# A two-layer graph network: 30 groups of 31 sorted and 22 plain tiles for 34 groups of 31 and 16

## What was changed

The groups become 30 of 31 sorted and 22 plain tiles, with a last one of 22 plain tiles (1643 tiles with padding, 1645 before; 1612 hold edges both times). Plain tiles go in units of 12 and 10 instead of 8 and 8, and the window of destinations that a plain part may touch is 96 nodes instead of 72. GpSimd's waits on TensorE's scatter matmuls are gone from layer 0; in layer 1 the waits per pair of gathers stay, with a longer table. The first two of the six chunks of plain projections are put after halves 11 and 12 of the turn's gather matmuls, the other four stay at the turn's end. To make room, `pre` has one buffer instead of two, and several small tiles share memory.

```diff
-PLAIN = 16
+PLAIN = 22
-TILES = 1645
+TILES = 1643
-PLAIN_WINDOW = 72
+PLAIN_WINDOW = 96
+PLAIN_UNIT = 12
-PAIR_STEPS = (-4, -3, -3, -2, -2, -1, -1, 0)
-CHUNK_STEPS = (1, 1, 2, 2, 3, 3, 4, 4)
-PAIR_UNITS = (0, 0, 1, 2, 3, 4, 5, 6)
+PAIR_UNITS = (0, 0, 1, 1, 2, 3, 3, 4, 5, 5, 6)
+PLAIN_HALVES = (11, 12)
...
-            def fill_buckets(m, s, turn, paced=False):
+            def fill_buckets(m, s, turn):
...
                 for c in range(len(CHUNKS)):
                     pool.wait_ge(evacuated_n, evacuated(m, c))
-                    if paced:
-                        pool.wait_ge(dense_sems[0].scattered, after_step(m - AHEAD, CHUNK_STEPS[c]))
                     pool.sem_inc(released, 1)
                     scatter(m, s, c)
...
-                    for i in range(v * UNIT, v * UNIT + nt):
-                        if paced and layer == 0 and i % 2 == 0:
-                            pool.wait_ge(dense_sems[0].scattered, after_step(m, PAIR_STEPS[i // 2]))
-                            pool.sem_inc(released, 1)
-                        if paced and layer == 1 and i % 2 == 0:
+                    for i in range(v * PLAIN_UNIT, v * PLAIN_UNIT + nt):
+                        if paced and i % 2 == 0:
                             pool.wait_ge(dense_sems[1].gathered, units(m, PAIR_UNITS[i // 2]))
                             pool.sem_inc(released, 1)
...
-                    gather_plain(0, n, s, paced=True)
-                    fill_buckets(n * 2 + (s + AHEAD), 1 - s, n + (s + AHEAD) // 2, paced=True)
+                    gather_plain(0, n, s)
+                    fill_buckets(n * 2 + (s + AHEAD), 1 - s, n + (s + AHEAD) // 2)
...
+                    if layer == 0 and i in PLAIN_HALVES:
+                        c = PLAIN_HALVES.index(i)
+                        project_plain(m, c, more, (bank + c) % 2)
...
-                dve.wait_ge(d.relu_done, step + 1)
-                dve.tensor_tensor(pre[:, slot, 0:nt, :], rows[s][:, t:t + nt, :], plain_part[layer][s][:, t:t + nt, :],
+                dve.wait_ge(d.relu_done, step + 2)
+                dve.tensor_tensor(pre[:, 0:nt, :], rows[s][:, t:t + nt, :], plain_part[layer][s][:, t:t + nt, :],
```

More of the change, by code:

```diff
@@ L47 @@
 PLAIN_CHUNKS = [(t, min(CHUNK, PLAIN - t)) for t in range(0, PLAIN, CHUNK)]
+UNIT_CHUNKS = PLAIN_UNIT // CHUNK
 NPC = len(PLAIN_CHUNKS)
@@ L60 @@
 LOAD_PARTS = ((0, LOAD_UNITS * UNIT), (LOAD_UNITS * UNIT, NODE_COLS - LOAD_UNITS * UNIT))
-PLAIN_UNITS = [(t, min(UNIT, PLAIN - t)) for t in range(0, PLAIN, UNIT)]
+PLAIN_UNITS = [(t, min(PLAIN_UNIT, PLAIN - t)) for t in range(0, PLAIN, PLAIN_UNIT)]
 NV = len(PLAIN_UNITS)
@@ L116 @@
 assert NG == NU and GROUP == UNIT
-assert NK % 2 == 1 and NL % 2 == 0 and FIRST_LOADS % 2 == 0 and NPC == 2 * NV and NV == 2 and LAST_TILES > UNIT
+assert NK % 2 == 1 and NL % 2 == 0 and FIRST_LOADS % 2 == 0 and NPC == UNIT_CHUNKS * NV and NV == 2 and LAST_TILES > PLAIN_UNIT
 PARAMS = {}
@@ L189, in first_step @@
     return NU + m * NK
-def after_step(m, k):
-    return first_step(m) + (k + 2)
 def plain_chunks(m, c):
@@ L277, in build @@
         counted_cols = (BUCKET + 1) * RANK_COLS
-        match_cols = BUCKET * NODE_COLS // 2
-        ranking = sb("ranking", [P, counted_cols + match_cols + NB * BUCKET])
+        marks_cols = BUCKET * NODE_COLS // 2
+        ranking = sb("ranking", [P, counted_cols + marks_cols + NB * BUCKET])
         counted = ranking[:, 0:counted_cols].rearrange("p (t j) -> p t j", j=RANK_COLS)
-        col_match = ranking[:, counted_cols:counted_cols + match_cols].bitcast(BF16).rearrange("p (t j) -> p t j", j=NODE_COLS)
-        column = ranking[:, counted_cols + match_cols:]
+        col_match = ranking[:, counted_cols:counted_cols + marks_cols].bitcast(BF16).rearrange("p (t j) -> p t j", j=NODE_COLS)
+        column = ranking[:, counted_cols + marks_cols:]
         equal = sb("equal", [P, 480], BF16)
@@ L292, in build @@
         late = sb("late", [P, 1])
[L293 to L297, removed]
+        ln_sum, ln_mean, ln_var, ln_std, ln_inv = [
+            window[:, :, :].rearrange("p s w -> p (s w)")[0:NODE_P, i * NODE_COLS:(i + 1) * NODE_COLS] for i in range(5)]
         ext = sb("ext", [P, 2, NB + PARTS])
@@ L308, in build @@
         dst_b = sb("dst_b", [P, GENERAL], I32)
-        dst_parts = sb("dst_parts", [P, GENERAL, 4])
+        dst_parts = window[:, :, :].rearrange("p s w -> p (s w)")[:, 0:GENERAL * 4].rearrange("p (t i) -> p t i", i=4)
         nodes_cols = NODE_COLS * D
@@ L314, in build @@
         e_cols = NODE_COLS * HALF_ROW
-        arena = sb("arena", [P, 2 * e_cols + turned_cols + max(turned_cols, 2 * TILES)])
-        attr_cols = 2 * QUARTER * P
+        dense_cols = 2 * max(UNIT * WINDOW, PLAIN_UNIT * PLAIN_WINDOW) + 3 * PLAIN_UNIT * D + EARLY * P // 2
+        arena = sb("arena", [P, 2 * e_cols + max(dense_cols, turned_cols + max(turned_cols, 2 * TILES))])
+        attr_cols = (PLAIN_UNIT + max(QUARTER, PLAIN - PLAIN_UNIT)) * P
         stage_cols = len(CHUNKS) * CHUNK * ROW
@@ L337, in build @@
         dst_all = cols(arena, at + TILES, TILES).bitcast(I32)
-        attr_buf = cols(side, 0, attr_cols, KD).rearrange("k (s e) -> k s e", s=2)
+        attr_buf = [cols(side, 0, PLAIN_UNIT * P, KD), cols(side, PLAIN_UNIT * P, attr_cols - PLAIN_UNIT * P, KD)]
         stage = cols(side, attr_cols, stage_cols).rearrange("p (c t r) -> p c t r", t=CHUNK, r=ROW)
@@ L354, in build @@
         at = 2 * e_cols
[L355 to L360, removed]
+        match_cols = max(UNIT * WINDOW, PLAIN_UNIT * PLAIN_WINDOW)
+        dst_match = {width: [cols(arena, at + s * match_cols, tiles * width).rearrange("p (t w) -> p t w", w=width) for s in range(2)]
+                     for tiles, width in ((UNIT, WINDOW), (PLAIN_UNIT, PLAIN_WINDOW))}
+        at += 2 * match_cols
+        pre = cols(arena, at, PLAIN_UNIT * D).rearrange("p (t d) -> p t d", d=D)
+        at += PLAIN_UNIT * D
+        msg = cols(arena, at, 2 * PLAIN_UNIT * D).rearrange("p (s t d) -> p s t d", s=2, d=D)
+        at += 2 * PLAIN_UNIT * D
         src_early = [cols(arena, at, EARLY * P // 2).bitcast(BF16), src_rest[:, 0:EARLY * P]]
@@ L504, in load_attr @@
                 for rows_at, kd, attr in ((0, EDGE_DIM[0], attr0), (EDGE_DIM[0], EDGE_DIM[1], attr1)):
-                    sp.dma_start(attr_buf[rows_at:rows_at + kd, slot, 0:nt * P],
+                    sp.dma_start(attr_buf[slot][rows_at:rows_at + kd, 0:nt * P],
                                  attr[bass.ds(m, 1), :, at * P:(at + nt) * P].rearrange("a d e -> (a d) e"))\
@@ L521, in load @@
                 else:
-                    sp.wait_ge(plain_projected, (m - 1) * NPC + 2 * (q % 2 + 1))
+                    sp.wait_ge(plain_projected, (m - 1) * NPC + UNIT_CHUNKS * (q % 2 + 1))
                 sp.sem_inc(released, 1)
@@ L526, in load @@
                 else:
-                    load_attr(m, plain_at(m) + PLAIN_UNITS[q - NQ][0], UNIT, q % 2)
+                    load_attr(m, plain_at(m) + PLAIN_UNITS[q - NQ][0], PLAIN_UNITS[q - NQ][1], q % 2)
             def plain_at(m):
@@ L918, in evacuate_plain @@
                 act.wait_ge(plain_projected, m * NPC + (c + 1))
-                act.wait_ge(dense_sems[0].plain_used, plain_units(m - 1, c // 2))
+                act.wait_ge(dense_sems[0].plain_used, plain_units(m - 1, c // UNIT_CHUNKS))
                 act.wait_ge(plain_stored, m * 16 + 16)
@@ L978, in relu @@
                 act.wait_ge(d.scattered, step + 1)
-                act.activation(msg[:, slot, 0:nt, :], pre[:, slot, 0:nt, :], ACT.Relu).then_inc(d.relu_done, 1)
+                act.activation(msg[:, slot, 0:nt, :], pre[:, 0:nt, :], ACT.Relu).then_inc(d.relu_done, 1)
             def load_src_part(g, p, k):
@@ L1040, in dense_turn @@
                             evacuate(m + AHEAD, 1 - s, c)
+                    for c, half in enumerate(PLAIN_HALVES):
+                        if layer == 0 and half // 2 == u:
+                            evacuate_plain(m, c, (bank + c) % 2)
                 for v, (t, nt) in enumerate(PLAIN_UNITS):
@@ L1046, in dense_turn @@
                     if layer == 0:
-                        for c in range(2 * v, 2 * v + 2):
+                        for c in range(2 * v + len(PLAIN_HALVES), 2 * v + len(PLAIN_HALVES) + 2):
                             evacuate_plain(m, c, (bank + c) % 2)
@@ L1060, in last_plain @@
                     if layer == 0:
-                        for c in range(2 * v, 2 * v + 2):
+                        for c in range(UNIT_CHUNKS * v, UNIT_CHUNKS * (v + 1)):
                             evacuate_plain(m, c, c % 2)
@@ L1199, in prefix, with project_tiles @@
                 pe.matmul(ps_p[s][:, 0:NODE_COLS], lower_b[:, :], col_sum[:, :], start=True, stop=True).then_inc(prefixed, 1)
-            def project_tiles(slot, c, nt, bank):
+            def project_tiles(slot, at, nt, bank):
                 for i in range(nt):
-                    e = (c % 2 * CHUNK + i) * P
```

(25 more changed lines are left out.)

## The program it belongs to

```python
h = relu(layernorm(x))
msg = relu(h[src] + edge_attr_16 @ W_edge.T + b_edge)        # layer 0, 206250 x 64
agg = segment_sum(msg, dst, 6250)
t = (h + agg) @ W1.T + b1
x = x + relu(batchnorm(t)) @ W2.T + b2
h = relu(layernorm(x))
msg = relu(concat([h[src], edge_attr_64]) @ M_W.T + M_b)     # layer 1
agg = segment_sum(msg, dst, 6250)
x = x + relu(concat([h, agg]) @ U_W.T + U_b)
```

## The kernel as it stood

| | before |
|---|---|
| median time | 3039.43 us |
| profiled execution | 3041.53 us, span 3039.6 us |
| busy PE / DVE / ACT / POOL | 1735.9 / 1843.3 / 744.4 / 2254.7 us |
| POOL gathers (L798) | 1116, mean 1001 ns, idle before them 361.4 us |
| POOL scatters (L768) | 1054, mean 1072 ns, idle before them 342.4 us |

### Profiler output for the unedited kernel

One profiled execution on the slowest core, in us unless ns is written; L12 is line 12 of the kernel. 1 busy time (PEld: TensorE's weight loads), 2 busy tenths in 40 slices (PEclk: granted clock), 3 DMA queues, 4 the chain that ended last, 5 costly groups with the idle time before them and its releaser, 6 DMA issues. The chain is left out here.

```text
span 3039.6 us, 60974 instructions
## 1 busy us (share of the span) xinstructions
PE 1735.9 (57%) x19647; PEld 1505.9 (50%) x19647; DVE 1843.3 (61%) x2944; ACT 744.4 (24%) x1745; POOL 2254.7 (74%) x2185
## 2 busy tenths in 40 slices
PE   4455655455554555545555455553557777776763
PEld 3355555355543445434454354543436656565652
DVE  7664555445554455544555445554469998898882
ACT  2322222112221222212222122221253332222220
POOL 5777777777777777777777777777726777777774
PEclk9876666667676676666766667666769998999995
DMA  8887776787767877678776787766539999898871
GB/s 275 229 242 217 217 219 199 199 219 228 211 204 200 224 223 213 200 200 226 224 217 195 203 228 220 221 191 161 153 90 242 223 221 204 206 216 201 208 167 45
DMA packets 695287, 621.65 MB, mean 205 GB/s; under 512 B 495877, under 2 KB 605433, under 8 KB 690737
## 3 DMA queue, kind: packets, MB, share of 16 engines
q1 hardware_dynamic: 604152, 403.49, 52.4%
q0 software_dynamic: 69440, 107.94, 12.5%
q10 hardware_dynamic: 21624, 109.32, 11.2%
HBM read 351.93 MB, written 268.62 MB: 204 GB/s over the span
## 5 line engine op out<-in xcount | busy, mean ns | idle before, releaser
L798 POOL DMA_INDIRECT gathered_rows<-node_table_l,plain_slot x1116 | 1116.6, 1001 | 361.4 <-issue 316.7
L768 POOL DMA_INDIRECT edge_store<-side,slot_idx x1054 | 1130.3, 1072 | 342.4 <-issue 325.6
L1205 PE MATMUL ps_p<-w_both,side 80*128 80x128 f32 x3228 | 592.7, 347 | 738.6 <-DMA side<-attr 611.8
L1676 DVE TENSOR_TENSOR arena<-par,dst_rel 128x1024 f32<-128x1024 f32 (+1 forms) x476 | 524.8, 1103 | 672.0 <-PE ps_w L1272 671.5
L1205 PEld LDWEIGHTS ps_p<-w_both,side 80*128 80x128 f32 x3228 | 526.9, 250 | 767.5 <-issue 581.7
L979 ACT ACTIVATE arena<-arena 128x512 f32<-128x512 f32 (+1 forms) x616 | 366.4, 595 | 2013.0 <-DVE arena L1691 975.6
L1272 PE MATMUL ps_w<-arena 128*64 128x128 f32 (+1 forms) x5708 | 420.9, 299 | 80.7 <-ACT arena L979 55.8
L1272 PEld LDWEIGHTS ps_w<-arena 128*64 128x64 f32 x5708 | 326.8, 163 | 130.4 <-DVE arena L1676 49.5
L1688 DVE TENSOR_TENSOR arena<-ps_g,arena 128x512 f32<-128x512 f32 (+1 forms) x476 | 297.2, 624 | 86.7 <-PE ps_g L1256 82.7
L1691 DVE TENSOR_TENSOR arena<-ps_g,arena 128x512 f32<-128x512 f32 (+1 forms) x476 | 301.9, 634 | 16.4
L1272 PE MATMUL ps_p<-arena 128*64 128x128 f32 x3332 | 248.3, 296 | 92.9 <-DVE arena L1676 79.5
(11 more groups left out here) (139 smaller groups left out, 1893.6 us busy)
## 6 DMA issues: line engine op xcount, KB each, us to landing
edge_store<-zeros SPq DMA_DIRECT2D x34, 3300.0 KB
arena<-edge_store SPq DMA_DIRECT2D x34, 1650.0 KB, 11.2
side<-attr SPq DMA_DIRECT2D x172, 256.0 KB
arena<-edge_store SPq DMA_DIRECT2D x34, 1056.0 KB
src_rest<-mark_rows ACTq DMA_DIRECT2D x34, 832.0 KB
src_store<-src_rest SPq DMA_DIRECT2D x34, 832.0 KB
arena<-edge_store SPq DMA_DIRECT2D x34, 594.0 KB
plain_store<-plain_e SPq DMA_DIRECT2D x35, 512.0 KB
```

What stands on the lines that cost most here:

```text
L768: pool.indirect_dma_start(out=store, in_=stage[:, c, i, :], in_offset=None, out_offset=bass.IndirectOffsetOnAxis(ap=slot_idx[:, s, t + i:t ...
L798: pool.indirect_dma_start(out=rows[s][:, i, :], out_offset=None, in_=table[layer], in_offset=bass.IndirectOffsetOnAxis(ap=plain_slot[:, s, ...
L1205: last = pe.matmul(ps_p[bank][:, i * P:(i + 1) * P], attr_buf[:, slot, e:e + P], w_both[:, :], start=True, stop=True)
L1676: dve.tensor_tensor(dst_match[:, slot, 0:nt, 0:width], iota[:, 0:width].unsqueeze(1).broadcast_to([P, nt, width]), rel.unsqueeze(2).broadc ...
```

## Measured

Slower: a run takes 5.5% more time than it did.

The changed kernel took 3208.86 us (3198.07 to 3216.94, 8 runs) against 3040.8 us before, a ratio of 1.0548 with the interval 1.0532 to 1.0564: 168 us more.

The account below looks back on a forecast made before the run. The prediction took GpSimd, issuing indirect transfers one at a time, to bound both layers. Its terms were 3039 - 20 (layer 0) + 146 (layer 1) = 3165 us, range 3115 to 3190 us, slower at 0.91.

Parts of the forecast that it names:

- the same count of issues: Layer 0, GpSimd: 34 x 31 scatters and 558 gathers before, 30 x 31 and 682 after, 1612 issues both times.
- The waits on TensorE: Layer 0: 22 gaps over 900 us, 6.7 us in all, were not holding GpSimd; removing them gives nearly nothing.
- The strongest case for a faster kernel: Layer 0: removed waits caused the stretches; issues fall to 1.25 us, giving back 153 us, about 3032 us; faster 0.06.
- The first wrong term: Layer 0: the stretch above 1.25 us per GpSimd issue falls by an eighth with 34 to 30 groups, saving 20 us.
- The second wrong term: Layer 1: plain gathers rise from 558 to 682, 880 us against 734 us, 146 us more.
- 1.29 us per issue: Layer 1: GpSimd's time per gather, down from 1.316 us, since VectorE has fewer turns and GpSimd should wait less.
- the 880 us forecast for this layer: Layer 1 after the change: 682 gathers x 1.29 us, set by GpSimd alone.
- the 734 us set against them: Layer 1 before the change: 558 gathers x 1.316 us.

## Afterwards

### Why the forecast had the direction and the cause right, and came out 44 us low

**The main cause of the 168 us: 124 more indirect gathers in layer 1, on an engine that issues them one at a time, 0.30 us apart.** Layer 1 gathers only plain tiles, so going from 34 x 16 + 14 = 558 to 31 x 22 = 682 of them lengthens exactly that layer. Its gathers took 741.8 us before and 901.2 us after, 159.4 us of the 163.4 us between the profiled executions. Adding 129 gathers there to the old kernel, and nothing else, took it from 3040.29 to 3186.92 us; fetching 16 tiles instead of 22 per turn there in the changed kernel, with VectorE and TensorE at their full work (part of the sum is then left out), took it from 3208.86 to 2980.71 us.

**Layer 0 has the same count of issues, as forecast, and so nearly the same length.** 34 x 31 scatters and 558 gathers were 1612 issues, 30 x 31 and 682 are 1612 again. It ended at 2199.8 us for 2197.1 us. That the count is what sets it was shown by taking 174 gathers out of layer 0 of the changed kernel: it ended 217 us earlier. The 20 us that fewer groups were to save there did not come (below).

**The waits on TensorE held nothing, as forecast.** In the trace before, 22 gaps in 900 us were put down to them, none above the usual 0.3 us. Taken out of the old kernel alone they moved the time by a factor of 0.9992 (0.9972 to 1.0012). The strongest case for a faster kernel, that they hid 153 us inside the issues of layer 0, falls with that: a scatter took 1073 ns without them and 1072 ns with them.

**The first wrong term: minus 20 us in layer 0; it was plus 2.8 us.** The forecast let the stretch of POOL's issues (their time above the undisturbed one) shrink by an eighth with the groups, from 34 to 30. Summed over layer 0's 1612 issues, the time above 0.95 us was 154.5 us before and 158.5 us after; per turn it rose from 4.5 to 5.3 us. The step that failed is that it put the larger plain step of VectorE at nothing (the add of the fetched rows and the comparison of destinations behind it, now on 12 and 10 tiles instead of 8). The issues that ran beside that step carry 13.9 us of the stretch before and 32.9 us after. All the others carry 140.6 us before and 125.6 us after, so the fall came there (11%, with 12% fewer groups), and the plain step took it back.

**The second wrong term: plus 146 us in layer 1; it was plus 159.4 us.** The step that failed is 1.29 us per issue, argued from VectorE's being less busy; it measured 901.2 / 682 = 1.321 us. The argument held as far as it went: the mean gap before a gather fell from 0.319 to 0.305 us, and the stretch of gathers away from the plain step from 18.2 to 6.9 us. What it left out is the same as in layer 0: the gathers beside the plain step carry 42.2 us above 0.95 us each, for 18.2 us before. With the old units of 8 and nearly the same count, in the old kernel with the added gathers, it is 16.0 us, and an issue takes 1.294 us. So the 880 us forecast for this layer were 21 us low; the 734 us set against them were 8 us low as well (741.8), which hid part of the error by luck.

**What stretches an issue is a VectorE instruction that is already running.** In the changed kernel's layer 1, 279 gathers began while VectorE ran a tensor-tensor instruction (two tensors in, one out) with both operands in SBUF, the core's on-chip memory. They carry all 49.1 us above 0.95 us; the other 403 took at most 0.96 us, although in 203 of them such an instruction began while they ran. Where over 0.2 us of it was left, 104 of 108 gathers ended 0.81 to 0.82 us after it did; the other four had begun within 0.04 us of its start, and took 0.94 to 0.95 us. Before, the 287 gathers that began so carry all 36.4 us of layer 1. One turn of the changed kernel's timeline, first and second plain step, and a comparison that began after its gather (start us, duration us, engine, instruction):

```profile
2611.42 0.96 DVE L1704 TENSOR_TENSOR arena<-gathered_rows,side 128x768 f32<-128x768 f32 x1
2611.56 1.64 POOL L789 DMA_INDIRECT gathered_rows<-node_table_l,plain_slot  x1 [0.30 <-issue]
2612.30 1.35 DVE L1673 TENSOR_TENSOR arena<-par,plain_rel 128x1152 f32<-128x1152 f32 x1
2613.50 0.96 POOL L789 DMA_INDIRECT gathered_rows<-node_table_l,plain_slot  x1 [0.30 <-issue]
...
2623.05 1.15 DVE L1673 TENSOR_TENSOR arena<-par,plain_rel 128x960 f32<-128x960 f32 x1
2623.52 1.49 POOL L789 DMA_INDIRECT gathered_rows<-node_table_l,plain_slot  x1 [0.30 <-issue]
...
2627.82 0.94 POOL L789 DMA_INDIRECT gathered_rows<-node_table_l,plain_slot  x1 [0.30 <-issue]
2627.90 1.21 DVE L1673 TENSOR_TENSOR arena<-par,dst_rel 128x1024 f32<-128x1024 f32 x1
```

The gather that began during the add takes 1.64 us, the one that began during the second unit's comparison 1.49 us, and the one that began just before a comparison 0.94 us. In units of 8 that add took 0.69 us, in units of 12 it takes 0.96 us, so more of it can be left when a gather begins; 61 of the 64 gathers above 1.3 us ran beside the plain step, in nearly every turn. What the wider window and the larger units each add was not tried by itself. The Trainium skill's page "SBUF — State Buffer", section "SBUF: two separate sides", has a rule that bears on it: VectorE, in a two-port mode or with two inputs in SBUF against a GpSimd instruction that reads SBUF, and GpSimd share a pair of ports as an exclusive lock, which goes to whichever starts first for its whole instruction. For a gather that starts second, and takes its row numbers from SBUF, the trace agrees, with 104 of 108 above. That VectorE waits in its turn it does not show: the comparisons of eight tiles that began while a POOL issue ran took 1.215 us at the median, the others 1.227 us.

**TensorE's clock is a consequence and no cause.** Its mean over the middle of layer 1, between the levels of 1.2 and 2.4 GHz, fell from 0.93 to 0.83 of the upper one as TensorE's work thinned out behind the wait for rows (215 to 176 us busy in 300). It read 0.83 as well in the old kernel with added gathers, and 0.96 in the changed kernel with gathers taken out.

**The range was too narrow above.** It ended at 3190 us, 19 us under what was measured. The two terms, 23 and 13 us, lead from the forecast of 3165 us to about 3201 us, and the profiled execution reads 3203.0 us of span; the median of the changed kernel lies 6 us above that span, with 19 us between its fastest and slowest run. A top of 3190 us left 25 us for errors in two terms, and both were shaded in the kernel's favour, mostly by the same omission.

### What to carry to other kernels

Where an engine issues transfers without a pause, count its instructions per stage before and after a change of tiling: a trade that is even in one stage (a scatter for a gather, 1612 for 1612) can be a pure addition in another that has only one of the two. A wait that the trace shows with no more than the usual gap is not worth removing. A saving on an engine that does not end last buys nothing: VectorE, with four turns fewer, waited 87 us of 300 for rows, 27 us before. But longer instructions on such an engine can cost time on the one that does: the larger plain step raised the stretch beside it from 13.9 to 32.9 us in layer 0 and from 18.2 to 42.2 us in layer 1.

### What the runs showed of the hardware

An indirect gather of 128 rows costs GpSimd at least 0.94 us and a gap of 0.30 us, and taking one out gives back just that: 217 / 174 = 1.25 us. The time above it does not go with the number of issues: in layer 0 of the changed kernel it was 158.5 us with 1612 issues and 159.0 us with 1438, in layer 1 49.1 us with 682 and 53.9 us with 496. It goes with the VectorE instructions with both operands in SBUF that are running when an issue begins. In layer 0 of the kernel before, 160 of 1612 issues took over 1.3 us, and all 160 began during such an instruction; 64 of the 66 that ran beside the product of the prefix counts (1.77 us, 128 x 1550 elements) are among them.
